# Two token rounds of Strassen products and gates applied late, in a linear-attention kernel on eight cores

## The chip, the cores and the metric

The kernel runs on the 8 cores of one Trainium2 chip. Each core computes one of 8 sequences (2048 tokens, 2048 features) on its own; no data passes between cores. The time is that of the slowest core, in microseconds (us), and of a group of runs the median. Engines are called by their names in the profile: PE (TensorE), DVE (VectorE), ACT (ScalarE), POOL (GpSimd) and SP (SyncE, which only issues DMAs).

## The reference

```
xn = layernorm(x)                                  # T = 2048 tokens, D = 2048
q, k, v = silu(xn @ w_qkv.T)                       # 16 heads of 128
o_h = causal decayed linear attention(q_h, k_h, v_h)
r = rsqrt(mean(o*o, over all heads) + 1e-6)        # one root per token
gate = sigmoid(xn @ w_gate.T)
s = (gate * norm_w * o * r) @ w_out.T              # product O
g = silu(xn @ W_ffn.T + bias)                      # product F, W_ffn made from 4-bit weight planes
out = x + s * g
```

## The kernel before, in words

Everything is kept transposed: a matmul takes 128 features by 128 weights as the stationary block and 512 tokens as moving columns (128x512), and 16 of them, over the 16 feature chunks, make a tile of 128 output features by 512 tokens. xnT (normalised x, bf16) and O_sb (gated heads, bf16) each fill 64 KB of a partition's SBUF.

*Head stage.* `GROUPS` is a hand-written list of groups of 16 matmuls each: v, k, q and gate of each head. `make_order` puts attention steps (kv, sc, o, ss) and the pieces of the FFN weights (wt on ACT, wc on DVE) behind numbered groups; every engine's program runs over the same list. A head's o is multiplied on DVE by its gate as it leaves PSUM (L734), the squares are summed over heads (ss, L530), and behind the last ss DVE forms the roots r (L965 to L977), which go through DRAM to come back on all partitions as rsq_rep. The FFN weights are written to DRAM (wffn_scr) as they are made.

*Direct stage*, tokens 0 to 1023: for each of 16 blocks of output features two O groups and two F groups. The root is multiplied into the silu gate g (`gate_root`, L771), and `output_direct` makes s*g + x.

*Strassen stage*, tokens 1024 to 2047: `NQ` = 16 quads, F and O in turn. A quad computes 2 blocks of features by 2 blocks of 512 tokens with 7 products (m1 to m7) of 8 matmuls in place of 8 products. The moving side needs four sums or differences of halves of xnT or O_sb (`differences`, 4096 columns each), the stationary side four of the weights (`weight_sums`, four operations of 1024 columns), and the results are put together from PSUM by seven sums (`combine`: c11, u2, u4, u3, c22, c21, c12; c are outputs, u intermediates). The products take the 8 PSUM banks in a ring (`wait_ring`): a product waits until the sum that empties its bank has been made, eight products back. ACT copies m1 to SBUF (`copy_m1`, L1092), since two sums use it, and makes silu of F's outputs (`gates`, L1097). Before this stage the root is multiplied into O_sb for these tokens (`root_heads`, L800). Weights come by `load_pair` on ACT's queue (F) and on POOL's queue, cast from f32 to bf16 on the way (O); outputs and x go by SP's queue.

On ACT the order in a pair of quads is written out: two gates of the F quad, then the copy of the next quad's m1, then its two other gates.

## Time and profile before

| | us |
|---|---|
| median of 3 runs (1437.89 to 1443.55) | 1441.13 |
| the profiled execution's own time | 1437.21 |
| its span, slowest core (others 1433.0 to 1435.3) | 1435.7 |
| PE busy, in the page's count | 1405.9 |
| DVE busy | 880.3 |
| ACT busy | 521.7 |
| POOL busy (DMA issues included) | 163.7 |
| head stage, up to the first F and O tiles | 0 to about 1018 |
| direct stage | to 1233.6 |
| Strassen stage | to the end |

The busy time of PE is modelled from pipelined matmuls, so what PE waited for, and the distance between two equal pieces of its work, say more than its share. The other engines' shares are averages over three stages with different loads and are read stage by stage.

### The profile page before, as it was taken

What the parts mean: (1) busy time and instruction counts of PE and PEld (TensorE: products, weight loads), DVE (VectorE), ACT (ScalarE), POOL (GpSimd) and SP (SyncE); (2) the same over time, 40 slices, a digit from 0 to 9 for tenths busy, and PEclk for the clock granted to TensorE, in tenths of its full rate; (3) what the DMA queues carried; (4) which work ended last, traced back from release to release, by engine and by line L of the source; (5) the groups of instructions that cost most, each with busy time, mean ns of one, the idle gap of its engine ahead of it and who ended that gap; (6) DMA issues with size and microseconds to landing.
All of it is one profiled execution on the core that took longest, in us unless ns stands there. A gap on an engine that the chain in (4) does not pass through costs nothing.

```text
span 1435.7 us, 22367 instructions; the slowest of 8 cores (1433.0 to 1435.7 us)
## 1 busy us (share of the span) xinstructions
PE 1405.9 (98%) x7724; PEld 689.4 (48%) x7724; DVE 880.3 (61%) x1500; ACT 521.7 (36%) x608; POOL 163.7 (11%) x396
## 2 busy tenths in 40 slices
PE   6899999999999999999999999999999999999997
PEld 4555555544454554455454445554444444444443
DVE  6664578574456774457667445676653433897877
ACT  1465345345345544444455434453201001111111
POOL 1452011011111101101111111100000000000000
PEclk7999999999999999999999999999999999999999
DMA  9850967777797858778978788675376665977983
GB/s 216 249 147 8 144 116 124 128 129 113 126 144 113 134 93 142 120 120 142 144 116 133 125 134 134 101 127 110 74 184 156 147 158 133 183 182 156 190 162 97
DMA packets 70085, 195.79 MB, mean 136 GB/s; under 512 B 7380, under 2 KB 19796, under 8 KB 67800
## 3 DMA queue, kind: packets, MB, share of 16 engines
q0 software_dynamic: 33792, 117.45, 52.9%
q1 hardware_dynamic: 28280, 60.91, 15.0%
q10 hardware_dynamic: 7904, 16.01, 4.4%
q8 instruction: 64, 1.05, 0.3%
q14 instruction: 45, 0.37, 0.1%
HBM read 286.61 MB, written 25.17 MB: 217 GB/s over the span
## 4 chain that ended last, share of the span: by engine, by line
PE 87%; DVE 6%; DMA 3%; issue 2%; POOL 1%; ACT 1%; DVEq 0%; POOLq 0%; SPq 0%; ACTq 0%
PE pP L603 49%; PE pP L600 13%; PE pP L619 4%; PE pKV L603 2%; PE pSC L603 2%; PE pO L603 2%; DMA xtile<-x 2%; PE pTR L619 2%; PE pSC L619 2%; PE pO L619 2%; PE pKV L619 2%; PE pSS L619 1%; DMA pieces_sb<-wv 1%; DVE kv_f L710 1%; PE pTR L489 1%
## 5 line engine op out<-in xcount | busy, mean ns | idle before, releaser
L603 PE MATMUL pP<-xnT,wsl 128*128 128x512 bf16 x3584 | 802.6, 379 | 0.0
L603 PEld LDWEIGHTS pP<-xnT,wsl 128*128 128x128 bf16 x3584 | 344.7, 98 | 387.8
L1085 ACT ACTIVATE pieces_sb<-pieces_sb 128x2048 bf16<-128x2048 bf16 x128 | 243.6, 1903 | 7.0 <-DMA pieces_sb<-pn 6.9
L600 PE MATMUL pP<-wsl,xnT 128*128 128x512 bf16 x768 | 168.2, 379 | 0.0
L710 DVE SCALAR_TENSOR_TENSOR kv_f<-kv_f,bd,pKV 128x128 f32<-128x128 f32 x224 | 77.7, 347 | 82.4 <-PE pKV L500 64.0
L600 PEld LDWEIGHTS pP<-wsl,xnT 128*128 128x128 bf16 x768 | 74.6, 98 | 87.8
L750 DVE TENSOR_TENSOR pieces_sb<-pieces_sb 128x2048 bf16<-128x2048 bf16 x64 | 78.1, 1220 | 31.1 <-ACT pieces_sb L1085 31.1
L1034 ACT ACTIVATE pP<-pP 128x512 f32<-128x512 f32 x64 | 37.3, 583 | 146.5 <-PE pP L603 146.5
L696 DVE TENSOR_SCALAR k_td<-pTR,kdec 128x1024 bf16<-128x1024 bf16 x32 | 24.0, 751 | 106.8 <-PE pTR L489 106.8
L1024 ACT ACTIVATE q_dim<-pP 128x512 bf16<-128x512 f32 x64 | 38.2, 596 | 140.9 <-PE pP L603 140.9
L1046 ACT ACTIVATE g_t<-pP,biasW 128x512 f32<-128x512 f32 x32 | 22.0, 687 | 182.9 <-PE pP L603 182.9
L734 DVE SCALAR_TENSOR_TENSOR O_sb<-pO,normw_sb,gate 128x512 bf16<-128x512 f32 x64 | 47.9, 748 | 57.4 <-ACT sq L1072 57.4
L1029 ACT ACTIVATE O_sb<-pP 128x512 bf16<-128x512 f32 x64 | 38.0, 597 | 112.0 <-PE pP L600 112.0
L1218 POOL DMA_DIRECT2D pieces_sb<-pn x64 | 34.0, 531 | 384.2 <-DVE pieces_sb L750 352.7
L1024 ACT ACTIVATE k_dim<-pP 128x512 bf16<-128x512 f32 x64 | 38.2, 597 | 106.5 <-PE pP L603 106.4
L1222 POOL DMA_DIRECT2D pieces_sb<-pn x64 | 33.9, 529 | 262.3 <-DVE wst L764 262.3
L1097 ACT ACTIVATE g_t<-g_t,biasW 128x512 f32<-128x512 f32 x32 | 22.2, 718 | 94.0 <-DVE g_t L826 80.9
L771 DVE TENSOR_TENSOR g_t<-g_t,rsq_rep 128x512 f32<-128x512 f32 x32 | 21.8, 691 | 55.6 <-ACT g_t L1046 55.6
L764 DVE SCALAR_TENSOR_TENSOR wst<-pieces_sb,cpos,wacc 128x512 bf16<-128x512 bf16 x64 | 48.1, 752 | 11.6 <-DVE wacc L759 11.4
L723 DVE TENSOR_TENSOR sT<-pSC,mask_all 128x512 bf16<-128x512 f32 x64 | 43.8, 685 | 16.4 <-PE pSC L508 16.4
L755 DVE SCALAR_TENSOR_TENSOR wacc<-pieces_sb,cpos,wacc 128x512 f32<-128x512 bf16 x64 | 48.1, 752 | 7.0 <-DVE wacc L753 0.5
L600 PE MATMUL pP<-pieces_sb,xnT 128*128 128x512 bf16 x208 | 48.5, 389 | 2.3 <-ACT xnT L997 2.3
(237 smaller groups left out, 1548.7 us busy)
## 6 DMA issues: line engine op xcount, KB each, us to landing
pieces_sb<-pn POOLq DMA_DIRECT2D x128, 512.0 KB, 7.9
wsl<-wproj POOLq DMA_DIRECT2D x48, 512.0 KB, 11.0
xtile<-x SPq DMA_DIRECT2D x16, 1024.0 KB, 10.5
outT<-outb SPq DMA_DIRECT2D x49, 256.0 KB, 4.8
wsl<-wout POOLq DMA_DIRECT2D x20, 512.0 KB, 6.4
wffn_scr<-wst SPq DMA_DIRECT2D x64, 128.0 KB, 6.2
wsl<-wffn_scr SPq DMA_DIRECT2D x16, 512.0 KB, 6.0
xT_fc<-xT SPq DMA_DIRECT2D x16, 512.0 KB, 5.7
```

Source lines behind the costliest of these rows:

```text
L600: i = e.matmul(pP[G % 3][:], xnT[:, c * T + b * 128:c * T + (b + 1) * 128], rhs, start=(c == 0), stop=(c == NFC - 1))
L603: i = e.matmul(bank(G)[:], wsl[w % NW][:, c * 128:(c + 1) * 128], rhs[:, c * T + b * 512:c * T + (b + 1) * 512], start=(c == 0), stop=(c = ...
L619: i = e.matmul(pbank(n, m)[:], wblk(n, block)[:, c * 128:(c + 1) * 128], moving[:, c, :], start=(c == 0), stop=(c == 7))
L710: r = e.scalar_tensor_tensor(out=kv_f[:, i * 128:(i + 1) * 128], in0=kv_f[:, p * 128:(p + 1) * 128], scalar=bd[:, h:h + 1], in1=pKV[:, i * ...
L723: e.tensor_tensor(out=sT[c % 2][:].rearrange("p (j m) -> p j m", m=128), in0=pSC[:].rearrange("p (j m) -> p j m", m=128), in1=mask_all[:, ...
L734: e.scalar_tensor_tensor(out=O_sb[:, h * T + c * 512:h * T + (c + 1) * 512], in0=pO[:], scalar=normw[:, h:h + 1], in1=gate[:, c * 512:(c + ...
L750: e.tensor_sub(out=pnr[b][:, 0:2048], in0=pnr[b][:, 0:2048], in1=pnr[b][:, 2048:4096]).then_inc(v_sub, 1)
L755: mark(e.scalar_tensor_tensor(out=wacc[:], in0=pnr[b][:, 512:1024], scalar=cpos[:, 1:2], in1=wacc[:], op0=ALU.mult, op1=ALU.add))
L764: e.scalar_tensor_tensor(out=wst[b][:], in0=pnr[b][:, 1536:2048], scalar=cpos[:, 3:4], in1=wacc[:], op0=ALU.mult, op1=ALU.add).then_inc(v_ ...
L1024: e.activation(out=dst[:, gb * 512:(gb + 1) * 512], in_=pP[G % 3][:], func=AF.Silu).then_inc(a_proj, 1)
L1029: e.activation(out=dst[:, :, gb * 128:(gb + 1) * 128], in_=pP[G % 3][:].rearrange("p (h d) -> p h d", d=128), func=AF.Silu).then_inc(a_pro ...
L1085: e.activation(out=half, in_=half, func=AF.Tanh, scale=0.5).then_inc(a_pn, 1)
```

## The change

*Head stage.* Only the gates of tokens 0 to 1023 are computed beside their head (14 groups a head in the mean in place of 16; 224 in all). For tokens 1024 to 2047, O_sb gets o without its gate. Early in the stage (behind group 24) xnT's four blocks and four differences of them are written to DRAM (xb_scr, xd_scr).

*Gate quads.* Behind the heads come 4 direct groups (gates of heads 0 and 8, tokens from 1024), then 7 Strassen quads "G" that make the gates of heads p and p + 8, p = 1 to 7. ACT makes tanh(x/2); DVE forms (tanh + 1) times root in place (`gate_root`, the 0.5 is already in O_sb); POOL multiplies that into O_sb (`apply_gate`). For the first half of tokens DVE multiplies the roots into O_sb (`root_heads`, two operations a head, three heads beside each of the quads 2 to 6), and SP writes those halves to DRAM (ob_scr).

*Two rounds.* All of F and O are Strassen quads: round 0 for tokens 1024 to 2047, round 1 for tokens 0 to 1023. Between them xnT and O_sb are refilled from DRAM (`reload_x`, `heads_view`), and the first F quad of round 1 (`ND`) is computed whole, with 4 x 16 matmuls. An O tile's sum goes to a temporary, is multiplied by g, and added to x into x's own tile, which is stored.

```diff
@@ make_groups
-        groups += [(kind, h, tg) for kind in ("q", "gate") for tg in range(NTG)]
-    groups += [("F", fc, tg) for fc in range(2) for tg in range(2)]
-    for fc in range(NFC):
-        groups += [("O", fc, tg) for tg in range(2)]
-        if fc + 2 < NFC:
-            groups += [("F", fc + 2, tg) for tg in range(2)]
+        groups += [("q", h, tg) for tg in range(NTG)]
+        groups += [("gate", h, tg) for tg in range(2)]
+    groups += [("G", h, tg) for h in (0, 8) for tg in (2, 3)]
+def make_quads():
+    quads = [(0, "G", p) for p in range(1, NPAIR)]
+    for r in range(2):
+        quads += [(r, "F", 0), (r, "F", 1)]
+        for p in range(NPAIR):
+            quads.append((r, "O", p))
+            if p + 2 < NPAIR:
+                quads.append((r, "F", p + 2))
+    return quads
@@ tensor_program
+            if (kind, p) == ("O", 0):
+                if r == 0:
+                    e.wait_ge(g_app, 4 * NPAIR)
+                else:
+                    for k in range(NPAIR):
+                        e.wait_ge(d_or[k], 16)
@@ vector_program
+        def gate_root(p, what):
...
+            e.scalar_tensor_tensor(out=g, in0=g, scalar=1.0,
+                                   in1=halves(rsq_rep[:, tok * 512:(tok + 1) * 512]),
+                                   op0=ALU.add, op1=ALU.mult).then_inc(v_gr, 1)
+        def sum_out(n, what, m, src):
...
+                if kind == "G" and p >= 3:
+                    e.wait_ge(g_app, 4 * (p - 2))
@@ combine
-                if what == "u2" and 0 < n < NQ - 1:
+                if what == "u2" and n + 1 < NQ and n + 1 != ND:
                     weight_sums(n + 1)
+                if n == 1 and what == "c12":
+                    for first in ("c11", "c12", "c21", "c22"):
+                        gate_root(0, first)
+                if 2 <= n < 9 and what in ("c11", "u2", "u4", "u3"):
+                    gate_root(n - 1, outs(n - 2)[("c11", "u2", "u4", "u3").index(what)])
+                if 2 <= n < 8 and what in ("u4", "u3", "c21"):
+                    h = 3 * (n - 2) + ("u4", "u3", "c21").index(what)
+                    if h < NH:
+                        root_heads(h)
+                if (kind, p) == ("F", 1) and what in ("u3", "c22", "c21", "c12"):
+                    o_difference(r, ("u3", "c22", "c21", "c12").index(what))
@@ scalar_program
+        for n, (r, kind, p) in enumerate(QUADS):
+            if n != ND:
+                copy_m1(n)
...
+            if kind != "O":
+                for what in outs(n):
+                    gates(n, what)
...
+            if n == NO7:
+                e.wait_ge(pe_m, START[n + 1])
+                e.wait_ge(d_obs, 16 * NH)
+                for k in range(NPAIR):
+                    e.dma_start(out=heads_view(k), in_=ob_dram[k]).then_inc(d_or[k], 16)
@@ gpsimd_program
+        def apply_gate(p, what):
...
+            e.wait_ge(v_gr, applied(p, what))
+            e.tensor_tensor(out=cols, in0=cols, in1=g, op=ALU.mult).then_inc(g_app, 1)
```

**DVE in a quad.** Before, the first F quad of the Strassen stage (line numbers are those of the kernel before; in the names g_t is the gate tile, rsq_rep and wsl hold intermediates): four weight sums, then the sums out of PSUM, and nothing else.

```order
L818 TENSOR_TENSOR xnT<-xnT 128x1024
L820 TENSOR_TENSOR xnT<-xnT 128x1024
L822 TENSOR_TENSOR xnT<-xnT 128x1024
L826 TENSOR_TENSOR g_t<-pTR,rsq_rep 128x512
L826 TENSOR_TENSOR rsq_rep<-pO,rsq_rep 128x512
L826 TENSOR_TENSOR wsl<-pKV,rsq_rep 128x512
L826 TENSOR_TENSOR rsq_rep<-pSC,rsq_rep 128x512
L826 TENSOR_TENSOR g_t<-pSC,wsl 128x512
L826 TENSOR_TENSOR g_t<-pP,rsq_rep 128x512
L826 TENSOR_TENSOR g_t<-pP,wsl 128x512
```

Of the change, a gate quad (line numbers of the changed kernel: L893 the last weight sum, L903 gate times root, L912 a root into half a head's columns, L916 and L929 the sums).

```order
L893 TENSOR_TENSOR wsl<-wsl 128x1024
L903 SCALAR_TENSOR_TENSOR g_lo<-g_lo,rsq_rep 128x512
L916 TENSOR_TENSOR wsl<-pP,u_t 128x512
L903 SCALAR_TENSOR_TENSOR g_lo<-g_lo,rsq_rep 128x512
L912 TENSOR_TENSOR O_sb<-O_sb,tmp 128x512
L912 TENSOR_TENSOR O_sb<-O_sb,rt 128x512
L916 TENSOR_TENSOR u_t<-pTR,u_t 128x512
L903 SCALAR_TENSOR_TENSOR g_hi<-g_hi,rsq_rep 128x512
L912 TENSOR_TENSOR O_sb<-O_sb,tmp 128x512
L912 TENSOR_TENSOR O_sb<-O_sb,rt 128x512
L929 TENSOR_TENSOR g_hi<-pTR,wsl 128x512
L929 TENSOR_TENSOR g_hi<-pKV,u_t 128x512
```

Four gates times root and six root multiplies have come between the sums, ten operations with two inputs in SBUF.

**ACT between two quads.** Before, with two gates (L1097), the next quad's m1 (L1092), and two gates:

```order
L1097 ACTIVATE g_t<-g_t,biasW 128x512 x2
L1092 COPY rsq_rep<-pP 128x512
L1097 ACTIVATE g_t<-g_t,biasW 128x512 x2
L1092 COPY rsq_rep<-pP 128x512
L1101 DMA xnT<-wffn_scr 128x2x1024 x2
```

Of the change, in the gate quads (L1136 the tanh, L1122 the copy of m1):

```order
L1122 COPY wsl<-pP 128x512
L1136 ACTIVATE g_hi<-g_hi 128x512 x4
L1122 COPY wsl<-pP 128x512
L1136 ACTIVATE g_lo<-g_lo 128x512 x3
L1136 ACTIVATE g_hi<-g_hi 128x512
L1122 COPY wsl<-pP 128x512
```

All four gates of a quad now stand ahead of the next quad's copy.

**POOL behind the heads.** Before, weight loads alone:

```order
L1215 DMA wsl<-wout 128x2048 x16
L1292 DMA xnT<-wout 128x2x1024 x4
L1292 DMA wsl<-wout 128x2048 x2
L1292 DMA xnT<-wout 128x2x1024 x4
L1292 DMA wsl<-wout 128x2048 x2
```

Of the change, the weight loads (L1419) and the multiplies into O_sb (L1427) of the first gate quads:

```order
L1419 DMA set_a<-wproj 128x2048 x2
L1427 TENSOR_TENSOR O_sb<-O_sb,g_lo 128x512
L1427 TENSOR_TENSOR O_sb<-O_sb,g_hi 128x512
L1427 TENSOR_TENSOR O_sb<-O_sb,g_lo 128x512 x2
L1419 DMA set_b<-wproj 128x2048 x2
L1427 TENSOR_TENSOR O_sb<-O_sb,xnT 128x512 x4
L1419 DMA wsl<-wproj 128x2048 x2
```

Between two weight loads POOL has four multiplies of 512 columns.

## Rows read from the trace of the kernel before

**Rows 1.** Page, parts 1 and 2: busy us; DMA share in 40 slices
```profile
PE 1405.9 (98%) x7724; PEld 689.4 (48%) x7724; DVE 880.3 (61%) x1500; ACT 521.7 (36%) x608; POOL 163.7 (11%) x396
...
DMA  9850967777797858778978788675376665977983
```

**Rows 2.** Waits of PE by line: us in total, times, longest
```profile
PE pSC L508 <- DVE sT L723: 1.9, 6, 0.3
...
PE pKV L603 <- DVE outb L776: 0.9, 1, 0.9
```

**Rows 3.** Timeline of PE, first Strassen quad: start, us, engine, line
```profile
1235.28 1.89 PE L619 MATMUL pTR<-xnT 128*128 128x512 bf16 x8
1237.01 1.89 PE L619 MATMUL pO<-xd,xnT 128*128 128x512 bf16 x8
```

**Rows 4.** Windows, head stage and Strassen stage
```profile
200.00:1000.00 800.00, 798.37 (x4494) 394.44 (x4492) 488.08 (x880) 372.25 (x390) 89.31 (x169) 1.00 0.78 126
...
1250.00:1430.00 180.00, 177.61 (x823) 80.30 (x821) 147.18 (x228) 30.01 (x47) 7.77 (x12) 1.00 0.76 160
```

**Rows 5.** Timeline of DVE, an O quad's last output, an F quad's beginning
```profile
1265.31 0.68 DVE L838 TENSOR_TENSOR O_sb<-pP,wsl 128x512 f32<-128x512 f32 x1
...
1267.57 0.68 DVE L826 TENSOR_TENSOR g_t<-pP,rsq_rep 128x512 f32<-128x512 f32 x1
1268.17 0.68 DVE L826 TENSOR_TENSOR rsq_rep<-pSS,rsq_rep 128x512 f32<-128x512 f32 x1
1268.77 0.68 DVE L816 TENSOR_TENSOR xnT<-xnT 128x1024 bf16<-128x1024 bf16 x1
...
1271.76 0.68 DVE L826 TENSOR_TENSOR wsl<-pTR,rsq_rep 128x512 f32<-128x512 f32 x1
```

**Rows 6.** Timeline of DVE, a scalar_tensor_tensor and what follows it
```profile
522.57 0.75 DVE L734 SCALAR_TENSOR_TENSOR O_sb<-pO,normw_sb,gate 128x512 bf16<-128x512 f32 x1 [1.61 <-ACT sq L1072]
523.24 0.42 DVE L743 TENSOR_TENSOR sq<-sq,sq 128x512 bf16<-128x512 bf16 x1
```

**Rows 7.** Timelines of PE and DVE after the last sum of squares
```profile
1021.86 3.62 PE L603 MATMUL pP<-xnT,wsl 128*128 128x512 bf16 x16
...
1022.20 0.69 DVE L965 TENSOR_SCALAR outb<-pSS 128x512 f32<-128x512 f32 x1 [5.43 <-PE pSS L530]
1025.00 3.35 DVE L968 RECIPROCAL outb<-outb 128x512 f32<-128x512 f32 x1 [2.10 <-ACT outb L1076]
...
1031.19 2.28 DVE L806 TENSOR_TENSOR xd<-xnT 128x4096 bf16<-128x4096 bf16 x1
```

**Rows 8.** Timelines of ACT and DVE around a copy of m1
```profile
1252.21 0.72 ACT L1097 ACTIVATE g_t<-g_t,biasW 128x512 f32<-128x512 f32 x1 [1.94 <-DVE g_t L826]
1252.84 0.56 ACT L1092 COPY rsq_rep<-pP 128x512 f32<-128x512 f32 x1
...
1252.63 0.68 DVE L826 TENSOR_TENSOR g_t<-pP,wsl 128x512 f32<-128x512 f32 x1
1253.64 0.69 DVE L838 TENSOR_TENSOR outb<-pSS,rsq_rep 128x512 f32<-128x512 f32 x1 [0.33 <-ACT rsq_rep L1092]
```

**Rows 9.** Timelines of POOL and DVE; last, POOL's by line
```profile
98.58 0.43 POOL L1241 TENSOR_SCALAR wacc<-wacc 128x1 int32<-128x1 int32 x1 [0.15 <-POOL wacc L1238]
...
98.28 0.69 DVE L892 TENSOR_TENSOR mask_all<-mask_all,kv_bf 128x512 bf16<-128x512 bf16 x1
...
L1249 POOL TENSOR_SCALAR wacc<-wacc x36: 190/190/193, 46.5 to 125.4; 128x1 f32<-128x1 f32 x36
```

**Rows 10.** DMA: queues (packets, MB, share), loads' landing us
```profile
q0 software_dynamic: 33792, 117.45, 52.9%
q1 hardware_dynamic: 28280, 60.91, 15.0%
...
xnT<-wout POOLq DMA_DIRECT2D x12, 512.0 KB, 12.5
```

**Rows 11.** Timeline of PE, its first matmuls
```profile
1.87 9.15 PE L546 MATMUL pKV<-O_sb 128*128 128x512 bf16 x28 [1.87 <-DVE O_sb L909]
```

787 lines of the change are left out of this document (443 added, 344 removed).

## The prediction

> **What bounds the kernel now.** Four views, in this order. The busy shares on the page put the matmuls at 98% of the span, twice any other engine's weight [rows 1]; because matmul ends are modelled, that share alone proves little, so the list of what TensorE waited for comes next. Outside the first 100 us its largest entry is 1.9 us in all, over six waits, and the largest single wait in the last two stages is 0.9 us [rows 2]. The timeline then gives the price: two products of eight 128x512 matmuls start 1.73 us apart, 0.216 us per matmul [rows 3]. The windows show the cover: VectorE is 61% busy in the head stage and 82% in the Strassen stage, the DMA engines 78% and 76%, and the clock is full in both [rows 4]. So the span is the number of matmuls times 0.216 us plus the start, and anything that lets VectorE fall behind becomes TensorE's wait. The profiled execution took 1437.2 us (span 1435.7), 3.9 us under the median of the three timed runs (1441.1). I sum against 1437.2 and add the 3.9 at the end.
>
> **What is removed.** Direct: 1920 matmuls of 128x512 after the heads and 1024 for gates. Changed: 38 Strassen quads of 56 are 2128, the one quad done whole is 64, the gates of the first half 512 and the two gate heads done directly 64. That is 2944 against 2768: 176 fewer, times 0.216 = **-38.0 us**. The 128x128 work stays.
>
> **VectorE's debt in the seven gate quads.** A quad lasts 7 x 1.727 = 12.1 us on TensorE. On VectorE independent sums follow each other every 0.60 us, four weight sums take 2.99, a tile of output (sum, gate, residual) 2.26 [rows 5]. A scalar_tensor_tensor of this size has a pitch of 0.67 [rows 6]; I take it for gate times root. A multiply of a root into half a head has the shape and types of a 0.60 one. A gate quad with three heads rooted beside it: 7 x 0.60 + 3.0 + 4 x 0.67 + 6 x 0.60 = 13.5 us. Behind it comes a hop that before avoids by its order on ScalarE: now all four tanhs of a quad stand ahead of the copy of the next quad's m1, and VectorE's next sum needs that copy. From the last sum's start: 0.68, tanh 0.63, copy 0.56, and 0.24 until VectorE starts, 2.1 against a pitch of 0.6, so 1.5 us idle [rows 8]. Together 15.0 for 12.1 us of TensorE.
>
> The chain, with time 0 at the first product. The root chain holds VectorE until 9.3 [rows 7]. Quad 0: 7.2 + 1.5, and 1.5 for its second weight set, asked for about 2 us before time 0 and landing 12.5 us later by the median of such loads, under more traffic [rows 10]: 19.5. Quad 1, with the four gates of the first pair: 4.2 + 3.0 + 2.7 = 9.9: 29.4. Quad 2 may not overwrite before GpSimd has multiplied these four into O. That multiply (512 columns, two inputs in SBUF) has no row. Bounds: 0.69, the same shape on VectorE [rows 5], and 3.35, the slowest 128x512 operation of the trace [rows 7]. I take 1.0, near the lower end since the fixed part is no larger on GpSimd (0.19 for one element [rows 9]). Four of them from 0.1 us after the first gate: +2.1, so 31.5. Quads 2 to 6: 5 x 15.0 = 75: 106.5. The quad behind them (F of pair 0; one head, 12.6): 119.1. Next, up to its last gate times root, 8.0, and GpSimd's last multiply, 1.1: **128.2**. Only then may the first O product start, which TensorE reaches at 9 x 12.09 = 108.8. Stall 19.4. Then four differences of 2.2 each (duration 2.28, overlapping by 0.08 like the sums) [rows 7] with three sums between, 10.8 in all, end at 139; m4, sixth of that quad, is due at 128.2 + 8.6 = 136.8: another 2.2. Sum **+21.6 us**. Up to some 6 us of lag would have been free through the eight PSUM banks; it is not free here because the O quad waits for the last gate itself.
>
> **The shared port.** A one-input operation of GpSimd takes 0.19 us at its least, yet one took 0.43: it began during a VectorE multiply of two SBUF tensors and ended 0.04 us after it [rows 9]. GpSimd was held. The other direction has no row, as GpSimd never ran long here: zero below; above, VectorE stands still whenever its next instruction has two SBUF inputs. I take the full price. A multiply of 1.0 starts about 0.1 us behind a gate's end; the sum from PSUM behind it passes (0.6), the next weight sum, gate or root stands 0.58 us. Three of four per quad meet one, seven quads: 12.2. The four at quad 2 all wait behind VectorE's run of gates: 1.9 more. **+14.1 us** (0 to 20; at 0.69 us a multiply 5).
> The Trainium skill, "SBUF — State Buffer", section "Who interferes with whom", says that a VectorE instruction with two SBUF inputs and a GpSimd instruction that reads SBUF exclude each other for the whole instruction, whoever is first. Its "GPSIMD Engine Reference", section "Elementwise — side-by-side cycle accounting", has 4497 ns against 2293 for an addition of 2048 columns; a quarter of it, 1.1 us and more, as an estimate from that page, would raise the sum by some 3 us; its section "Engine selection" would leave elementwise work on VectorE altogether.
>
> **Smaller terms.** *Between the rounds:* O's first half comes back in eight loads, 4.2 MB, while the whole quad and one F quad run (13.8 + 12.1 = 25.9 us). A MB of plain DMA costs 3.5 us of all 16 engines (15.0% of the span for 60.9 MB), a cast weight set, 1.05 MB as written, 6.8 (52.9% for 117.45 MB) [rows 10]. Due there: 14.8 for O, 6.8 and 3.5 for two weight sets, 3.7 stores, 7.4 of x: 36 us of work in 25.9. If O's loads got their turn first they would be hidden; served evenly they land 6 to 9 late. I take **+3** (0 to 9). *After the first O quad* VectorE is 7 us behind and gains 1.5 a pair (F 7.2 + 1.5, O 13.9, against 24.2): **+1**. *Head stage:* the same VectorE and ScalarE work less 32 gate evictions, in 224 groups in place of 256, is about 68% in place of 61%; waits may grow from 1.9: **+1** (0 to 5). *Last quads:* two O quads stand together, 1.8 us more lag: **+1** (0 to 2). *Covered:* the 8 MB written from the early xnT and its differences (28 us of DMA) fall where the page has DMA nearly idle (5 tenths and 0 in the third and fourth of 40 slices) [rows 1]; if that cover went, weight loads would be late by part of it. The 3.1 MB read back into xnT has 13.8 + 3.5 us for 11 us of DMA; late by 3, it would vanish behind VectorE's debt.
>
> Sum: -38.0 + 21.6 + 14.1 + 3 + 1 + 1 + 1 = +3.7, 1440.9 on the profiled scale, **1445** on the median's.
>
> **Rivals.**
> 1. *GpSimd doesn't hold VectorE* (0.2). For it: no row shows that direction. The 14.1 falls away: 1431 (1424 to 1438), faster.
> 2. *Debt larger: the multiply above 1.2 us* (0.2), slower. At 1.5 us each blocked instruction stands 1.08 in place of 0.58, 21 x 0.5 = +10.5, and the four at quad 2 +2: 1457. It decides from about 1.15 us on, where the time passes 1448. Against it: nothing but the low fixed part. The reload between rounds at its upper end (+6) adds in the same direction.
> 3. *The debt stays hidden* (0.08): if the root multiplies or gates ran at the faster bf16 pitch (2.26 against 4.2 for 7, say 9.6 us a quad), VectorE would keep up and about 1410 comes out. Against it: one input of each is f32, and rows of that kind all have 0.60.
> 4. *The clock falls in the wait* (0.07): a stall of 19 to 30 us at one place is longer than any here. At the start 28 matmuls took 9.15 us in place of 6.0 [rows 11], so up to 3 us a stall: 1451.
>
> **How the numbers follow.** My case, 1438 to 1454, has 0.45. The range takes in rival 1 from its middle and rival 2 up to some 1.5 us a multiply plus the reload: 1427 to 1461, which leaves out 0.2: rival 3, half of rival 1's lower part and the far end of rival 2. 0.5% of the median (1434 to 1448) is about what these runs can tell from nothing. Faster: three quarters of rival 1, rival 3, a little of mine: 0.25. Within 0.5%: 0.22 of mine, a quarter of rival 1, half of 4 and an edge of rival 2: 0.35. Slower: the rest, 0.40.
>
> **What would show it.** Right: TensorE gapless into the sixth or seventh gate quad with VectorE above 95% busy there, a wait of 20 to 35 us before the first O product released by GpSimd or VectorE, idle of 1.5 us before VectorE's first sum of each quad put down to ScalarE's copy, and two-input VectorE operations longer than 0.69 beside GpSimd's multiplies. No stretched ones means rival 1. Multiplies over 1.2 us mean rival 2. A wait on the eight loads at the second round's first O product prices the reload. Wrong: TensorE's waits outside the start under 10 us, or many new waits in the head stage.

## The result, and the profile after

The changed kernel is slower: 1515.68 us median against 1439.51 for the kernel before on the same chip, a ratio of 1.0522 with a 95% interval of 1.0488 to 1.0556. The prediction was 1445, its range ended at 1461, and slower had the largest chance, 0.40. So the side with the largest chance came, and the size was far off: 3.7 us of net loss were forecast and some 75 came. (A few executions of several kernels here were disturbed and took far longer; ratios and intervals leave them out.)

The page of the changed kernel, lines of its first two parts:

```profile
span 1513.1 us, 22920 instructions; the slowest of 8 cores (1483.5 to 1513.1 us)
...
PE 1393.3 (92%) x7548; PEld 676.4 (45%) x7548; DVE 1050.7 (69%) x1734; ACT 534.7 (35%) x630; POOL 212.5 (14%) x444
...
PEclk8999989999999999999999999999889999799999
```

The first line to read is PE's, against [rows 1]. It has 176 matmuls fewer, as counted. At 0.216 us each its busy time should be 1405.9 - 38.0 = 1367.9; it is 1393.3, 25.4 more. Its idle time is 1513.1 - 1393.3 = 119.8 where it was 29.8, 90.0 more. So the change did not lose the 41.7 us that the forecast's terms add up to, but 115.4: 90.0 in waits and 25.4 in matmuls that ran at a lower clock behind the waits. The digits of PEclk show 8 and 7 where before had 9 after its first slice.

What TensorE waited for (total, times, longest; before, [rows 2]):

```profile
PE pKV L664 <- DMA wsl<-wffn_scr: 20.2, 1, 20.2
PE pO L562 <- DVE O_sb L797: 18.5, 5, 8.0
PE pP L656 <- POOL O_sb L1427: 10.4, 1, 10.4
PE pO L562 <- DVE O_sb L801: 8.6, 1, 8.6
...
PE pP L656 <- DMA xnT<-xd_scr: 5.7, 1, 5.7
PE pSC L548 <- DVE sT L784: 5.0, 12, 0.7
PE pP L656 <- DVE g_lo L929: 3.9, 1, 3.9
...
```

L562 is attention in the head stage, L656 a Strassen product, L664 the whole quad between the rounds. The waits lie in three places, and three times of the timeline put a size on each. TensorE starts its first Strassen product here:

```profile
955.27 1.89 PE L656 MATMUL pTR<-xnT,set_a 128*128 128x512 bf16 x8
...
1111.28 3.15 PE L656 MATMUL pP<-O_sb,set_a 128*128 128x512 bf16 x7 [10.38 <-POOL O_sb L1427]
...
1308.29 3.89 PE L664 MATMUL pKV<-xnT,wsl 128*128 128x512 bf16 x11 [20.21 <-DMA wsl<-wffn_scr]
```

- *Head stage.* Before had run 259 groups by 1021.86 [rows 7]; the changed kernel has 228 ahead of its first product. Less 31 groups of 3.45 us that is 914.8; it came at 955.27: **+40.5**, where +1 was forecast.
- *Gate quads.* From there to the first O product 9 quads should take 108.8 us; they took 156.0: **+47.2**, where 33.5 was forecast (19.4 of debt, 14.1 of port).
- *From the first O product to the end*: 401.8 us, where 30 quads, one of them whole, are 1688 matmuls or 364.4 us, and 8.1 us follow the last product as before: **+29**, where 7.2 was forecast (2.2 of debt behind the first O product, 3 between the rounds, 1 and 1).

The sum, -38.0 + 40.5 + 47.2 + 29 = +79, is the +77.4 between the two spans within 1.5 us.

These are times of core 3, the slowest of the profiled execution. In the mean of eight cores, before and after, the losses are smaller at both ends and the same in the middle: +36, +47 and +23.

**The head stage.** The windows (busy us and count of PE, PEld, DVE, ACT, POOL, then granted clock, DMA share, GB/s) show where:

```profile
130.00:200.00 70.00, 65.09 (x398) 33.09 (x396) 45.44 (x75) 26.01 (x31) 7.40 (x14) 1.00 1.03 218
200.00:260.00 60.00, 53.30 (x308) 26.91 (x309) 38.84 (x69) 26.62 (x27) 7.38 (x14) 0.91 0.82 140
...
370.00:400.00 30.00, 21.98 (x131) 11.37 (x129) 14.19 (x21) 14.67 (x15) 3.17 (x6) 0.89 0.99 159
400.00:590.00 190.00, 188.39 (x1068) 93.34 (x1067) 124.43 (x224) 93.66 (x94) 24.33 (x46) 1.00 0.81 137
```

The share of a long quiet stretch is harmless (0.81, and before's was 0.78 [rows 4]). The losses are where the DMA engines are full, or have just been: at 130 to 200, where the 8 MB of x and its differences are written, with the wait of 8.6 us that follows at 206, and for 30 us behind the value heads (370 to 400 here; 590 to 620 and 810 to 840 look alike, with DMA shares of 1.00 and 0.97). GpSimd's queue, which issues the loads, shows what happens there; ScalarE's row shows who is late:

```profile
349.90 0.53 POOL L1347 DMA_DIRECT2D pieces_sb<-pn  x1 [9.93 <-DVE pieces_sb L816]
350.42 2.12 POOL L1344 DMA_DIRECT2D wsl<-wproj  x4
353.13 0.53 POOL L1351 DMA_DIRECT2D pieces_sb<-pn  x1 [0.59 <-DVE wst L830]
357.09 0.53 POOL L1347 DMA_DIRECT2D pieces_sb<-pn  x1 [3.43 <-DVE pieces_sb L816]
```
```profile
376.17 1.91 ACT L1227 ACTIVATE pieces_sb<-pieces_sb 128x2048 bf16<-128x2048 bf16 x1 [12.16 <-DMA pieces_sb<-pn]
```
```profile
382.75 0.27 PE L562 MATMUL pO<-q_dim,kv_bf 128*128 128x128 bf16 x1 [8.02 <-DVE O_sb L797]
```

A value head frees four slabs at once and four loads go out in 2.1 us, with plane loads on both sides. ScalarE stands 12.16 us for a plane; behind it in its queue is the square of o, behind that VectorE's eviction of pO, and TensorE needs that bank. Over the head stage ScalarE stood 42.5 us for planes, 6.9 before.

The four loads at once are not new. The kernel before has them too, but a pause of the planes follows:

```profile
362.33 2.11 POOL L1215 DMA_DIRECT2D wsl<-wproj  x4 [6.46 <-PE pP L600]
...
365.70 0.53 POOL L1222 DMA_DIRECT2D pieces_sb<-pn  x1 [0.73 <-DVE wst L764]
...
392.56 0.53 POOL L1218 DMA_DIRECT2D pieces_sb<-pn  x1 [15.67 <-DVE pieces_sb L750]
```

Between those two plane loads lie 27 us. In the changed kernel three more plane loads are issued in the 28 us behind 353.13 (357.09, 363.87, 381.03). The reason stands in the change itself. Weight pieces take three groups each; 64 of them fill 192 of the 198 groups that are left behind head 0, where before there were 228, so the change sets them without a gap (cut; `BASE` is a head's first group):

```diff
-    for h in range(1, NH):
...
-            starts = (-4, -1, 2)
-        pieces += [BASE[h] + s for s in starts]
+    pieces = [BASE[1] + 1 + 3 * u for u in range(64)]
```

**The early writes.** SP issues the first of the eight writes at 129.90, and VectorE later waits for a write of FFN weights:

```profile
129.90 7.46 SPq L1293 DMA_DIRECT2D xb_scr<-xnT  x4
```
```profile
204.86 0.75 DVE L830 SCALAR_TENSOR_TENSOR wst<-pieces_sb,cpos,wacc 128x512 bf16<-128x512 bf16 x1 [9.76 <-DMA wffn_scr<-wst]
```

That write (128 KB) had been issued at 166.10 and took 38.7 us to land, where the median over the kernel is 4.6. TensorE's 8.6 us at 206 are behind VectorE's 9.76.

**The gate quads.** VectorE between two first sums of a quad, 17.96 us apart; the two rows with 1.3 and 1.6 us are the same operations that elsewhere take 0.68. Beside them GpSimd's multiply:

```profile
1031.32 0.69 DVE L929 TENSOR_TENSOR g_hi<-pP,wsl 128x512 f32<-128x512 f32 x1 [1.44 <-PE pKV L656]
...
1033.13 1.34 DVE L887 TENSOR_TENSOR wsl<-wsl 128x1024 bf16<-128x1024 bf16 x1
...
1037.97 1.33 DVE L903 SCALAR_TENSOR_TENSOR g_lo<-g_lo,rsq_rep 128x512 f32<-128x512 f32 x1
1039.23 0.68 DVE L912 TENSOR_TENSOR O_sb<-O_sb,tmp 128x512 bf16<-128x512 bf16 x1
1039.83 1.64 DVE L912 TENSOR_TENSOR O_sb<-O_sb,rt 128x512 bf16<-128x512 bf16 x1
...
1049.28 0.69 DVE L929 TENSOR_TENSOR g_lo<-pSS,wsl 128x512 f32<-128x512 f32 x1 [1.44 <-ACT wsl L1122]
```
```profile
1032.76 1.16 POOL L1427 TENSOR_TENSOR O_sb<-O_sb,g_lo 128x512 bf16<-128x512 bf16 x1 [5.36 <-DVE g_lo L903]
...
1039.45 1.48 POOL L1427 TENSOR_TENSOR O_sb<-O_sb,g_lo 128x512 bf16<-128x512 bf16 x1 [0.69 <-DVE g_lo L903]
```

GpSimd's multiply began at 1032.76 and ended at 1033.92; the VectorE operation with two SBUF inputs that began at 1033.13 ended 0.66 late. In the other direction the one at 1039.45 began while VectorE was in such an operation and took 1.48. This is the rule of the Trainium skill, "SBUF — State Buffer", section "Who interferes with whom", in both directions: the trace agrees, with 1.34 and 1.64 for 0.68 on VectorE and 1.48 for 1.16 on GpSimd. A VectorE sum with one input from PSUM that lay beside a multiply kept 0.68.

From 1027.63 on each quad leaves TensorE a wait of 1.8 to 3.9 us, and behind the longer ones the products run at a lower clock: eight matmuls in 3.48 us where 1.89 is usual.

```profile
1027.63 3.48 PE L656 MATMUL pKV<-xnT,set_b 128*128 128x512 bf16 x8 [3.94 <-DVE xnT L929]
```
```profile
1050.00:1100.00 50.00, 40.80 (x168) 16.93 (x166) 44.64 (x59) 9.05 (x15) 16.57 (x14) 0.90 0.34 98
```

**Between the rounds.** ScalarE issues the reload of x (four of 1 MB) and the next two quads' weight sets. In its queue (ACTq: time in issue):

```profile
1253.77 0.60 ACTq L1151 DMA_DIRECT2D xnT<-xb_scr  x1
...
1263.30 4.34 ACTq L1151 DMA_DIRECT2D xnT<-xb_scr  x1
...
1271.28 7.70 ACTq L1146 DMA_DIRECT2D wsl<-wffn_scr  x2
...
1288.22 27.40 ACTq L1248 DMA_DIRECT2D O_sb<-ob_scr  x8
```

The first two issues take 0.6 and 0.5 us, the later ones mostly 2.4 to 7.7 each, while the DMA engines are 0.96 busy (1250 to 1300); that the full engines are the reason was not tested. The first of the two sets (wsl, asked for from 1271.28, landed 33 us later in the median) is what the whole quad of 1308.29 waits for.

How long a core waits here differs from core to core in one and the same execution: the waits for the set and for the O blocks behind it are together 9.5 to 25.0 us on the eight cores, 15.7 in the mean. A comparison of one core's wait with another's says little.

### The profile page after: what moved, and what is told of

Read it like the earlier page. It is cut to its first block, busy times and chain, and to the rows that moved or that the text cites. A ratio compares the mean times of both kernels' runs of the same rounds, so it can differ in the third digit from the quotient of the medians.

```text
span 1513.1 us, 22920 instructions; the slowest of 8 cores (1483.5 to 1513.1 us)
## 1 busy us (share of the span) xinstructions
PE 1393.3 (92%) x7548; PEld 676.4 (45%) x7548; DVE 1050.7 (69%) x1734; ACT 534.7 (35%) x630; POOL 212.5 (14%) x444
## 3 DMA queue, kind: packets, MB, share of 16 engines
q0 software_dynamic: 34560, 125.84, 52.1%
q1 hardware_dynamic: 58264, 76.64, 17.4%
## 4 chain that ended last, share of the span: by engine, by line
PE 66%; DMA 13%; DVE 11%; issue 6%; ACT 2%; POOL 1%; ACTq 1%; DVEq 0%; SPq 0%; POOLq 0%
PE pP L640 25%; PE pP L637 12%; PE pP L656 9%; PE pKV L656 3%; PE pSC L656 3%; DMA pieces_sb<-pn 3%; PE pTR L656 3%; PE pSS L656 3%; PE pO L656 3%; DMA wffn_scr<-wst 3%; DVE kv_f L771 2%; DMA wsl<-wffn_scr 2%; DMA xtile<-x 2%; DVE O_sb L912 2%; DMA pieces_sb<-wv 1%
## 5 line engine op out<-in xcount | busy, mean ns | idle before, releaser
L640 PE MATMUL pP<-xnT,wsl 128*128 128x512 bf16 x2624 | 595.5, 381 | 0.0
L640 PEld LDWEIGHTS pP<-xnT,wsl 128*128 128x128 bf16 x2624 | 252.7, 99 | 281.7 <-issue 7.2
L1227 ACT ACTIVATE pieces_sb<-pieces_sb 128x2048 bf16<-128x2048 bf16 x128 | 243.6, 1903 | 42.7 <-DMA pieces_sb<-pn 42.5
L562 PE MATMUL pO<-q_dim,kv_bf 128*128 128x128 bf16 x240 | 35.1, 224 | 27.1 <-DVE O_sb L797 18.5
L1138 ACT ACTIVATE g_hi<-g_hi,biasW 128x512 f32<-128x512 f32 x36 | 24.6, 715 | 82.9 <-DVE g_hi L929 82.9
L821 DVE SCALAR_TENSOR_TENSOR wacc<-pieces_sb,cpos,wacc 128x512 f32<-128x512 bf16 x64 | 48.1, 752 | 6.7
L656 PE MATMUL pP<-xnT,set_a 128*128 128x512 bf16 x168 | 41.4, 403 | 9.7 <-DMA xnT<-xd_scr 5.7
L825 DVE SCALAR_TENSOR_TENSOR wacc<-pieces_sb,cpos,wacc 128x512 f32<-128x512 bf16 x64 | 47.7, 746 | 2.0
L717 DVE BATCH_NORM_STATS2 wacc<-xtile 128x6 f32<-128x512 f32 x64 | 39.5, 679 | 13.2 <-DMA xtile<-x 13.2
```

What stands on the lines that cost most here:

```text
L640: i = e.matmul(pP[G % 3][:], wsl[w % NW][:, c * 128:(c + 1) * 128], xnT[:, c * T + b * 512:c * T + (b + 1) * 512], start=(c == 0), stop=(c ...
L656: i = e.matmul(pbank(n, m)[:], wblk(n, weights)[:, c * 128:(c + 1) * 128], moving[:, c, :], start=(c == 0), stop=(c == 7))
L717: i = e.bn_stats(out=bns[:, tt * 24 + 6 * p:tt * 24 + 6 * p + 6], in_=xtile[tt % NX][:, p * 512:(p + 1) * 512])
L821: mark(e.scalar_tensor_tensor(out=wacc[:], in0=pnr[b][:, 512:1024], scalar=cpos[:, 1:2], in1=wacc[:], op0=ALU.mult, op1=ALU.add))
L825: mark(e.scalar_tensor_tensor(out=wacc[:], in0=pnr[b][:, 1024:1536], scalar=cpos[:, 2:3], in1=wacc[:], op0=ALU.mult, op1=ALU.add))
L1227: e.activation(out=half, in_=half, func=AF.Tanh, scale=0.5).then_inc(a_pn, 1)
```

## The experiments

Twelve kernels ran, in three groups of four. The kernel before had a median of 1436.6, 1436.3 and 1436.4 us beside them. On that scale the changed kernel, by its ratio, is at 1511.4 (1506.5 to 1516.3); a gain below is the difference of the ratios times 1436. The changed kernel did not run again beside them, and its interval alone is 4.9 us to either side: with the intervals of the runs, a gain of 5 or 6 us is not clear of nothing, one of 8 only just.

Stages are resolved better than times. The table has, from each kernel's profiled execution, means over its eight cores: the start of the first Strassen product, from there to the first O product, and from there to the end (us). An asterisk marks a stretch that the edit is meant to change.

| | head stage | gate quads | rest |
|---|---|---|---|
| changed kernel | 949.2 | 155.8 | 395.8 |
| e1 | 944.6* | 155.6 | 395.7 |
| e2 | 946.4 | 155.6 | 394.6* |
| e3 | 946.5 | 147.1* | 398.3 |
| e4 | 945.4 | 130.9* | 396.0 |
| e5 | 937.1* | 155.5 | 397.0 |
| e6 | 932.2* | 155.8 | 398.5 |
| e7 | 946.0 | 156.2 | 394.6* |
| e9 | 928.9* | 148.2* | 394.4* |
| e10 | 946.3 | 156.1 | 388.4* |
| e12 | 945.4 | 155.1* | 394.4 |

Without an asterisk the head stage is 945.4 to 949.2, the gate quads 155.5 to 156.2, and the rest 394.4 to 398.5: what lies within these is no effect.

**e1: the eight writes spread out.**
```
-            if G == 24:
-                for i, (c0, tg) in enumerate(((0, 0), (8, 0), (0, 1), (8, 1))):
-                    e.dma_start(out=xb_dram[i], in_=block(xnT, c0, tg)).then_inc(d_xbs, 16)
...
                     spill(a)
+                    if a < 4:
+                        e.dma_start(out=xb_dram[a], in_=block(xnT, c0, tg)).then_inc(d_xbs, 16)
+                    elif a < 8:
+                        e.dma_start(out=xd_dram[(0, 2, 1, 3)[a - 4]], ...)
```


> The changed kernel with one edit: the eight 1 MB writes of the early xnT and its differences no longer go out in one burst behind group 24, but one at a time, each behind the write of a weight piece. Theory (the burst fills the DMA engines from 130 to 200 us, so that the first pieces' loads and the first piece's own write, queued behind it on SP's queue, come late; ScalarE and VectorE wait for them, and with them TensorE): the waits at 188 and 206 us (1.8 and 8.6 us) go, and with the clock that falls in them 12 to 15 us in all. Rival (the even spacing of the weight pieces alone makes the loads late): less than 4 us, and the waits come back in the same place.

Measured: 1508.99 us, ratio 1.0517 (1.0484 to 1.055). The waits at 188 and 206 are gone, and one of 9.0 us stands at 237: TensorE's list has "pO L562 <- DVE O_sb" with 25.0 us over four waits, where the two entries had 27.1 over six. On this core, the slowest, the wait moved with the bytes. In the mean of the cores the head stage is 944.6, 0.8 below the lowest of the kernels that leave it alone: by its number this is the rival, and this way of spreading gains next to nothing.

**e2: the two first sets of the second round on GpSimd's queue.**
```
-            if n + 2 < NQ and QUADS[n + 2][1] == "F":
+            if n + 2 < NQ and QUADS[n + 2][1] == "F" and n + 2 not in (ND, ND + 1):
                 load_set(n + 2)          # scalar; the two are issued by gpsimd
```


> The changed kernel with one edit: the weight sets of the first two quads of round 1 are asked for on GpSimd's queue, no longer on ScalarE's behind the four reloads of xnT. Theory (the whole quad waits 20.2 us on the slowest core because its weights stand behind 4.2 MB in one queue): that wait falls below 6 us and the kernel gains 10 to 20 us; cores on which the wait was on O's reload gain less. Rival (the 16 DMA engines are full there, whatever the queue): the wait moves to the reload of xnT or of O and the gain is under 5 us.

Measured: ratio 1.052 (1.0497 to 1.0543), no gain. In place of 20.2 us for the set, TensorE waits on the slowest core 17.9 us for the reload of xnT. The rest of the kernel takes 394.6 us, as without the edit. The queue of the two sets is not what costs; the rival's reading, full DMA engines, fits.

**e3: the hop taken out.**
```
                 for i, what in enumerate(outs(n)):
+                    if i == 2 and n != ND:
+                        copy_m1(n + 1)
                     gates(n, what)
```


> The changed kernel with one edit: ScalarE copies the next quad's m1 after two of a quad's four gates, as before the change, not after all four. Theory (VectorE idles 1.44 us a gate quad for that copy, and is what bounds the gate quads): the distance from one gate quad to the next falls from 17.96 to 16.5 us, TensorE's wait there from 3.9 to 2.5, in all 9 to 14 us less with what the clock gives back. Rival (the idle is filled by other work or TensorE isn't waiting for VectorE's sums): less than 3 us.

Measured: 1503.78 us, ratio 1.0465 (1.0446 to 1.0484), 8.2 us gained, a little under the 9 to 14 expected. The gate quads take 147.1 in place of 155.8. The products that wait are now 16.43 us apart, 1.53 less; the prediction had 1.5:

```profile
1026.44 2.36 PE L656 MATMUL pKV<-xnT,set_b 128*128 128x512 bf16 x8 [3.94 <-DVE xnT L929]
1042.87 1.89 PE L656 MATMUL pTR<-xnT,wsl 128*128 128x512 bf16 x8 [2.50 <-DVE g_hi L929]
```

**e4: the multiply on GpSimd made as narrow as it can be.**
```
-            e.tensor_tensor(out=cols, in0=cols, in1=g, op=ALU.mult).then_inc(g_app, 1)
+            e.tensor_tensor(out=cols[:, 0:1, 0:1], in0=cols[:, 0:1, 0:1],
+                            in1=g[:, 0:1, 0:1], op=ALU.mult).then_inc(g_app, 1)
```


> The changed kernel, but GpSimd multiplies one column of each 512 by its gate and leaves the rest of O without it (a part of the computation is left out). Theory (GpSimd's multiplies of 1.16 us hold four of VectorE's two-input operations a quad, 0.66, 0.66, 0.96 and 0.96 us): these four take 0.68 again, the distance between gate quads falls from 17.96 to 14.7 us, TensorE's waits there from 3.9 to about 1, and the kernel gains 18 to 28 us. Rival (these operations are long for another reason): their durations stay and the gain is the 1.2 us of the last multiply.

Measured: 1487.19 us, ratio 1.0351 (1.0323 to 1.038), 24.6 us gained. No VectorE operation is long any more. The two rows that had it, in the window of one quad (busy us, mean ns):

```profile
L912 DVE TENSOR_TENSOR O_sb<-O_sb,rt 128x512 bf16<-128x512 bf16 x4 | 2.7, 687 | 0.0
...
L887 DVE TENSOR_TENSOR set_a<-set_a 128x1024 bf16<-128x1024 bf16 x1 | 0.7, 683 | 0.0
```

The same rows of the changed kernel have means of 1320 and 1340 ns. The waiting products are 14.73 us apart (1044.16 and 1058.89), with TensorE's wait 1.36 in place of 3.94:

```profile
1044.16 1.89 PE L656 MATMUL pP<-xnT,set_a 128*128 128x512 bf16 x8 [1.36 <-DVE g_lo L929]
...
1058.89 1.46 PE L656 MATMUL pP<-xnT,set_b 128*128 128x512 bf16 x6 [1.36 <-DVE xnT L929]
```

That is the debt without the port; the prediction had 15.0. Over the whole stretch, from the first Strassen product to the first O product, 130.9 us are left of 155.8, where the prediction without its port term had 128.2. So the multiplies on GpSimd cost 24.9 us there; the kernel leaves nearly all of that work out, but e12 below puts it in full on VectorE, and the stretch is as long as with GpSimd.

**e5: half of the planes' bytes.**
```
+            cols = 2048 if u < 2 else 1024
-            e.dma_start(out=pnr[u % 2][:, 2048:4096], ...)
+            e.dma_start(out=pnr[u % 2][:, 2048:2048 + cols], ...)      # load_p alike
```


> The changed kernel with every load of the weight planes from the third piece on cut to half its columns (0.25 MB in place of 0.5 MB twice a piece; the operations on the planes stay, on stale columns: half of the planes' data is left out, so the FFN weights are not the reference's). Theory, the DMA engines' supply: the 40.5 us that the head stage lost are waits of ScalarE and VectorE for planes and of TensorE's banks behind them, and the clock's fall after them. Then the head stage ends near 925 us in place of 955, the waits of 8 to 9 us at 206, 383, 602 and 822 go, and the time falls by 25 to 35 us, to about 1480 to 1490. Rival, the order in the engines' queues: a piece every three groups leaves ScalarE and VectorE no slack whatever the data. Then the waits stay, and the time falls by less than 8 us.

Measured: 1499.76 us, ratio 1.0434 (1.04 to 1.0468), 12.6 us gained, between the two. The DMA share of 400 to 590 us fell from 0.81 to 0.61, yet waits of 8.28 us at 204 and 5.49 at 378 are left of 8.59 and 8.02. The theory had the mean load of the DMA engines as the cause; at most it is a part of it.

**e6: two of the four slabs later.**
```
-                if SLABS[w - NW][3] == G:
+                kind, _, part, last = SLABS[w - NW]
+                if last + (3 * (part - 1) if kind == "v" and part > 1 else 0) == G:
```


> The changed kernel with the third and fourth of the four slabs that come free at the end of a value head loaded three and six groups later (nothing left out; both are still issued at least 6 groups, 20 us, before their use). Theory, the burst: four slab loads beside two plane loads in a few us make the planes late, which the waits of 8.0, 3.1 and 5.3 us at 383, 602 and 822 us are; they shrink to under 3 us each, and the time falls by 8 to 16 us, to about 1500 to 1508. Rival: the same bytes only come later, and a wait of the same length stands a few groups on; under 4 us.

Measured: 1497.1 us, ratio 1.0423 (1.0407 to 1.0439), 14.2 us gained with not one byte less (125.84 MB in that queue, as in the changed kernel), no less than e5's 12.6 by halving the plane bytes (the two are not told apart). The queue at the same place, and what is left of the wait of 8.02:

```profile
351.22 1.07 POOL L1344 DMA_DIRECT2D wsl<-wproj  x2
...
360.98 0.53 POOL L1344 DMA_DIRECT2D wsl<-wproj  x1 [2.56 <-PE pP L640]
...
372.69 0.53 POOL L1347 DMA_DIRECT2D pieces_sb<-pn  x1 [6.97 <-DVE pieces_sb L816]
```

The last plane load shown is issued at 372.69; in the changed kernel that one came at 381.03. The only wait left there is 1.5 us at 400; those at 602 and 822 are gone. In the mean of the cores the head stage ends at 932.2, some 14 us before the kernels that leave it alone: the burst behind a value head, beside planes without a pause, was some 40% of the head stage's loss.

**e7: the reload with rows of 2 KB.**
```
-            e.dma_start(out=block(xnT, c0, tg), in_=xb_dram[i])       # x4, 512 columns
+            e.dma_start(out=both(xnT, 8 * i, 1024), in_=xb_dram[i])   # x2, 1024 columns
```


> The changed kernel with the reload between the rounds as two transfers of 2 MB with rows of 2 KB in place of four of 1 MB with rows of 1 KB; they are issued 10 and 4 us later than the first and as late as the last of the four (nothing left out; the spills of these blocks have 2 KB rows too). Theory, the packets: the reload and the sets behind it are late because small packets cost the DMA engines and ScalarE's queue twice their bytes; TensorE's wait of 20.2 us at the round change falls to 5 to 12 us, and the time by 8 to 15 us, to about 1501 to 1508. Rival, the bytes: 4 MB and four sets of 1 MB and the O blocks take the engines as long in any form, and the later start adds to it; the wait is 20 to 26 us and the time within 5 us of the changed kernel, on either side.

Measured: 1509.51 us, ratio 1.0484 (1.0465 to 1.0503), 5.5 us gained, an interval that touches the changed kernel's. TensorE's wait at the round change is 7.6 us on the slowest core, as the theory had it, but behind it stands another, which the theory hadn't:

```profile
PE pKV L667 <- DMA wsl<-wffn_scr: 7.6, 1, 7.6
...
PE pSS L659 <- DMA O_sb<-ob_scr: 5.0, 1, 5.0
```

And that core was a lucky one: on the eight cores the two waits are together 4.8 to 17.4 us, 13.3 in the mean where the changed kernel had 15.7, and the rest of the kernel takes 394.6, within the unchanged ones. A gain by the wider rows is not shown. Nor did the narrow rows cost the DMA engines more for their bytes: in 60 us around the round change ScalarE's queue moved 7.46 MB in 41.4% of the engines' time, here 8.68 MB in 52.0%, 3.3 and 3.6 us a MB.

**e8: all gates in the head stage, two rounds kept.**
```
-    groups += [("G", h, tg) for h in (0, 8) for tg in (2, 3)]
-    quads = [(0, "G", p) for p in range(1, NPAIR)]
+    groups += [("G", fc, tg) for fc in (0, 1) for tg in (2, 3)]      # first F quad whole
+    quads = []
-                e.tensor_tensor(out=cols, in0=cols, in1=g, ...)       # gpsimd
+            e.tensor_tensor(out=g, in0=g, in1=root, op=ALU.mult)      # F's g, as before
```


> A version of its own (nothing left out): all gates stay in the head stage as in the kernel before, so that there are no gate quads, no multiply on GpSimd and no debt of VectorE between the stages; the two token rounds stay, with Strassen products for every F and O quad but the first F quad of each round; the root is folded into the F gates; the reload between the rounds has rows of 2 KB, and the three first sets come by GpSimd's queue. It saves 112 of the matmuls of the kernel before, 24 us at 0.216 us. Theory, that the gate quads and their port are what the change lost beside the DMA supply: the head stage costs some 10 to 15 us more than before (the spills of x at 130 to 210 us and of O), the round change 8 to 20, and the time is 1430 to 1450 us, within 1% of the kernel before. Rival, that the two rounds themselves (spills, reload, a clock that each stall lowers) lose the larger part: 1465 us or more.

Measured: 1469.52 us, ratio 1.0231 (1.0214 to 1.0248). By its number the rival. (With its 256 groups back, this version also has the old places of the weight pieces, pauses included.) Two of its waits show why the theory's sum failed:

```profile
1059.24 1.01 PE L671 MATMUL pSC<-xnT,set_a 128*128 128x512 bf16 x2 [16.24 <-DVE set_a L906]
```

VectorE stood 12.4 us for the spill of the last head before it came to the first weight sums, an order of this version's own. The other, 17.7 us for the reload of x, belongs to the two rounds. The waits at 383, 602 and 822 us are absent, though the four loads at once are there.

**e9: four repairs together** (e3, e6, e7, the writes every second or third piece; the O blocks' reload behind x's).

> The changed kernel with four repairs at once (nothing left out): ScalarE's copy of the next quad's m1 after two gates, the late slabs behind a value head, the reload of x in rows of 2 KB with the O blocks' reload behind it, and the eight writes of x and its differences one after every second or third piece. Theory, the losses are separate and add up: 8 us of the copy's place, 18 of the slabs, 6 of the rows and up to 10 of the burst of writes, so 1470 to 1480 us. Rival, they share one bound (the DMA engines, or VectorE in the gate quads) and each gain is partly the same: 1490 us or more. By neither is it faster than the kernel before (1436), since GpSimd's multiply and VectorE's debt stay, some 30 us.

Measured: 1476.52 us, ratio 1.0274 (1.0256 to 1.0292), 35.6 us gained. The theory had 1470 to 1480, and the single gains (8.2 + 14.2 + 5.5 + 0.7) give 28.6. By stages it is 20.3, 7.6 and 1.4 us less. Nothing of the single gains is lost together, so the losses of the head stage and of the gate quads were separate. The first O product still waits 9.2 us for GpSimd and the round change 12.0.

**e10: no reload of x.**
```
         def reload_x(i):
-            e.dma_start(out=block(xnT, c0, tg), in_=xb_dram[i]).then_inc(d_xr[i], 16)
+            return
```


> The changed kernel without the four transfers that bring the first half's x back between the rounds (the second round then computes with the second half's x in its F quads: its output is not the reference's). Theory, the reload is what the second round costs: the wait of 20.2 us at the round change goes to under 2 us, and with the clock that falls there the time falls by 20 to 26 us, to 1490 to 1496. Rival, the sets on ScalarE's queue and the O blocks would be late in any case: a wait of 8 us or more stays and the gain is under 14 us.

Measured: 1504.42 us, ratio 1.048 (1.045 to 1.0509), 6.0 us gained: the rival. The wait for the set is gone and the next transfer in line takes most of its place:

```profile
PE pSS L656 <- DMA O_sb<-ob_scr: 13.1, 1, 13.1
```

The wait for the O blocks is 4.0 to 19.0 us on the eight cores, 10.1 in the mean, where both waits had 15.7; the rest takes 388.4 us, 6 us or more below the unchanged ones. Taking 4 MB out of the round change mostly lets TensorE arrive earlier at O's 4 MB.

**e11: e8 with its waits mended.**
```
-            if G == NHEADG:
-                o_difference(0, 0); o_difference(0, 1)
-            if G == NHEADG + 2:
+            if G == NHEADG + 1:
                 weight_sums(0)
+                if n == 0 and what in ("c11", "u4", "c22", "c21"):    # in combine
+                    o_difference(0, ...)       # only the third waits for the last spill
```


> The version with all gates in the head stage, mended in its waits (nothing left out): VectorE's first weight sums stand ahead of its O differences and only one of these waits for the last head's spill; the writes of x go out one after every second or third piece; the O blocks' reload waits for x. Theory: the waits of 16.2 us at 1059 and 8.7 us at 247 are of the order in the queues alone, and go with what the clock loses there: 1469.5 less 25 to 35 is 1435 to 1445 us, as fast as the kernel before or up to 0.6% slower; what its 24 us of matmuls gain, the reload of x between the rounds (17.8 us) takes back. Rival: VectorE's backlog of 9 us of O differences, 9 of the root and 5 of a quad only moves the wait into the first O quad; 1455 us or more.

Measured: 1451.29 us, ratio 1.0103 (1.0087 to 1.0119): between the two expectations, 6 us above the theory's. The waits of 16.2 and 8.7 us are down to under 2 and 3.1. One is as long as ever:

```profile
PE pKV L681 <- DMA xnT<-xb_scr: 19.1, 1, 19.1
```

Over the eight cores it is 9.7 to 21.3, 16.4 in the mean: most of what 112 matmuls less save (24.2 us). This version still is 15 us slower than before, and no version that ran beats the kernel before.

It also says what the head stage's loss was not. 7 of the 8 MB of early writes are in it, and so are the four loads at once; what it has back are the 32 gate groups and the pauses between the pieces. Its last sum of squares comes 2.3 us later than in the kernel before in the mean of the cores (5.8 on the slowest ones), and on its slowest core TensorE has no wait over 1 us between 250 and 1050 us. The changed kernel lost 36 us there in the mean.

**e12: the multiply on VectorE.**
```
+            e.wait_ge(v_gr, applied(p, what))                         # in gate_root
+            e.tensor_tensor(out=cols, in0=cols, in1=g, op=ALU.mult).then_inc(g_app, 1)
-                for what in outs(n - 2):
-                    apply_gate(n - 1, what)                           # gpsimd
```


> The changed kernel with the multiply of the gates into O on VectorE, each right behind its gate_root, and none on GpSimd (nothing left out). Theory, the shared port: GpSimd's multiplies cost VectorE 3.2 us a gate quad in blocked instructions, and VectorE's own would cost 4 x 0.67 = 2.7 us, so the quads stay 17 to 18 us apart, the wait for GpSimd of 10.4 us ahead of the first O quad shrinks to 5 to 8 us, and the time is 1505 to 1515 us: the work on GpSimd was worth nothing. Rival, the port is a small part and the offload helps: the quads are 20 us apart or more, and the time is 1525 us or more.

Measured: 1507.06 us, ratio 1.0468 (1.0449 to 1.0487); 7.8 us gained. The gate quads take 155.1 us, as before the edit, and the waiting products are 17.9 us apart, as with GpSimd's help:

```profile
1044.36 3.37 PE L656 MATMUL pTR<-xnT,wsl 128*128 128x512 bf16 x8 [3.75 <-DVE g_hi L934]
...
1062.27 1.01 PE L656 MATMUL pP<-xnT,set_a 128*128 128x512 bf16 x2 [3.75 <-DVE g_lo L934]
```

The wait ahead of the first O product did not shrink as expected: 10.3 us on four cores, 8.6 on four. The 7.8 us are not found in the gate quads, and where they lie is not shown. But the main point stands: giving GpSimd four multiplies a quad saved nothing. The Trainium skill, "GPSIMD Engine Reference", section "Engine selection", keeps elementwise work with two inputs on VectorE; the run agrees as far as that the stretch is no longer so, 155.1 against 155.8 us.

## Why the prediction was wrong, step by step

1. *The 176 matmuls less, -38.0 us.* The count is right (7724 to 7548). The price of 0.216 us holds only at full clock: TensorE's busy time fell by 12.6, not by 38.0 (step 8 has the rest).
2. *VectorE's debt, 15.0 us a gate quad.* Right: 14.73 with the multiply narrow (e4), and the hop alone 1.53 for a forecast 1.5 (e3). The whole chain without the port was 128.2 by the forecast and 130.9 in e4.
3. *The shared port, +14.1.* The mechanism was right and VectorE is held; the size was off. Taken was 1.0 us a multiply, 0.58 a meeting, 1.75 a quad. Measured was 1.16 undisturbed and 1.3 in the mean of the 32, and 3.2 us a quad (17.96 - 14.73), since a meeting cost 0.66 or 0.96 (0.81 in the mean) and all four multiplies of a quad met an operation, not three. In the whole stretch the term is 24.9 us (e4), 10.8 more than 14.1, out of 13.7 by which the stretch passed the forecast's 33.5. This is rival 2's mechanism at a smaller size: it had put 1.08 on a meeting. This step alone would have made some 1456 of the 1445.
4. *"TensorE gapless into the sixth or seventh gate quad".* Too late by one or two quads, and one wait was not in the chain: 5.7 us for the differences read back into xnT (971.50), in the first quad. The prediction had them late by 3 and that vanishing behind VectorE's debt; it did not vanish, VectorE stood 4.3 us for the product behind it. Then waits of 1.0 and 1.6 us stand at 1009.67 and 1018.35, and from 1027.63, some 34 products in, each quad has one of 1.8 to 3.9. The forecast had one stall of 20 to 35 us ahead of the first O product; there it was 10.4. Spread out, the waits keep the clock low on the way as well (granted 0.95 from 925 to 1050, 0.90 in the next 50 us).
5. *Head stage, +1 (0 to 5).* This is the step that failed most, by 39.5 us on the slowest core and 35 in the mean. It used shares of a whole stage (VectorE and ScalarE at 68% in place of 61%) and did not look at how the weight pieces had to be placed anew. Four slab loads at once were harmless while the planes paused behind them, and the change took the pauses: e6 gives 14.2 us back by moving two of the four, and e11, with pauses and gate groups back and 7 MB of the writes, is only 2.3 us late in the mean. The changed kernel with pauses in its 224 groups was not run, and there is hardly room for them.
6. *"Covered: the 8 MB written".* Wrong. The fourth slice of the page, with 0 in DMA use [rows 1], is 36 us long, enough for 28 us of DMA work, but the writes come too late for it: the slice ends near 143 us and the first write is issued at 129.90. What is left over runs beside the slab and plane loads, and late planes and a late write of FFN weights cost TensorE 1.8 and 8.6 us. e1, one write behind each piece, did not get it back; in e11, with the writes one after every second or third piece, the one wait left near there is of 3.1 us (242).
7. *Between the rounds, +3 (0 to 9).* Wrong. The sum had O's 4.2 MB, two sets, stores and x for the residual, but not the four reloads of xnT (4.2 MB), which the change has. The wait was 20.2 us on the slowest core, 15.7 in the mean. e10 shows that it isn't only the missing term: without the reloads O's blocks are 13.1 us late (10.1 in the mean), which was the forecast's own mechanism, above its upper end.
8. *The clock (rival 4, 0.07).* It was priced as up to 3 us for one stall, and was 25.4 us in all: 0.28 us for each us of new idle time. In e11, which has 32 us of new idle time and few waits, it is 5.1 us, 0.16 for each (1386.8 busy where 112 matmuls less give 1381.7). Rival 4 thus named the effect and sized it at an eighth.

What stays open: the experiments give back 35.6 of the 75 us by order alone (e9), and narrowing the multiply, which leaves work out, gave 24.6 by itself (e4); both in one kernel wasn't tried. The split of the clock's 25.4 us over the three places is read from windows, no run separates it. Whether the first O product's wait, 10.4 us and still 9.2 in e9, 7.5 in e4 and 8.6 to 10.3 in e12, is only VectorE's debt was not tested.

## What to carry to other kernels

When TensorE runs without gaps, count a change in two sums: what its instructions cost at full clock, and how much idle time it creates, which here cost another sixth (few long waits) to a quarter (many short ones) of itself in clock. A stage's mean share of an engine or of the DMA says nothing on whether a denser schedule fits: look for the places where several loads become possible at once, and for what pause in the other queues now absorbs them. Ask of a quiet stretch when it ends, not only how long it is. Work given to GpSimd was free for VectorE here only beside instructions with one input in PSUM. And before one core's wait is compared with another kernel's, look at how far it differs between the cores of one execution.
